# Gate rows copied to all partitions by DMA, in place of TensorE products with a selector

### What does this kernel compute?

```python
# blocks 0 and 1 (block 1 with its own weights, and 2 shared experts)
shared = silu(xf @ w1) * (xf @ w3) @ w2
s = sigmoid(concat([xf, tf]) @ router_W)
topk_idx = top_k(s + router_bias, 2)
s_sel = take_along_axis(s, topk_idx)
gates = where(denom > 1e-9, s_sel / (denom + 1e-9), 1 / 2)
combine = zeros((N, E)).at[arange(N)[:, None], topk_idx].add(gates)
h = gelu(einsum('nc,ech->enh', xf, W1e))
y = einsum('enh,ehc->enc', h, W2e)
x = x + (shared + einsum('ne,enc->nc', combine, y)) / 3      # / 4 in block 1
# block 2
def step(h, z_t):
    gate = sigmoid(h @ Wh.T + z_t @ Wz.T + b)
    return tanh(h * leak + gate * z_t)
x = x + scan(step, cond, x over time)
# block 3
x = x + softmax(q @ k.T / sqrt(8), causal) @ v @ c_proj_w + c_proj_b
```

### Which lines change?

For every chunk but the first (`SPREAD_PE = (0,)`) the gates are turned into 8 rows of fp32 in `grow` (two products add the high and the low fp16 half), and the sync engine's queue sends each row to all partitions of `gall`, two transfers of 128 KB for each of four pairs of experts. `M` then has no part on TensorE and takes no PSUM bank; VectorE waits for the pair's transfers and reads `gall`. `gall` is one buffer for both layers: a pair is sent when the multiply of the layer before it (`spread_before`) has read the old one. `grow` is kept per layer. The planner counts 4.5 us from the gate copy, or from that multiply, to the use. The attention units `S` become one family, taken in one order.

```diff
--- before.py
+++ after.py
@@ -51,6 +51,7 @@
 EAGER = .1
 DENSE = .62
 EARLY = {6: 0, 7: 1}
+SPREAD_PE = (0,)
 CAUSAL_PE = (0,)
 SHIFT = 16.0
 ONES = 120
@@ -126,6 +127,8 @@
         return {"pe": (.0017 * n * min(512 // n, SHARED[key[2]] if key[3] == "s" else E),)}
     if k == "A":
         return {"pe": ((.66, .38, .23, .28)[c],), "dve": (.69 if c != 2 else .55,)}
+    if k == "M" and c not in SPREAD_PE:
+        return {"dve": (.66,)}
     if k == "S":
         return {"pe": (.43 if key[4] == c // 2 and not diagonal(key) else .22,), "act": (.6,)}
     if k == "SC":
@@ -178,7 +181,7 @@
             "SCAN": [(("GATE", t), "act"), (("DECAY", t), "pool"), (("Z", c), "act")], "NEW": [(("SCAN", t), "dve")]}[kind]]
     for key in chain + [u[0] for u in units]:
         family = (key[:3] if key[0] in ("R", "SA", "SB", "E", "M", "GT") else key if key[0] == "Y" else
-                  key[0] if key[0] in ("STEP", "GATE", "SCAN", "NEW", "DECAY") else "P" if key[0] in ("KP", "QP") else key[:2])
+                  key[0] if key[0] in ("S", "STEP", "GATE", "SCAN", "NEW", "DECAY") else "P" if key[0] in ("KP", "QP") else key[:2])
         for eng, parts in costs(key).items():
             for i in range(len(parts)):
                 queues.setdefault((eng, family), []).append((key, i))
@@ -204,6 +207,11 @@
 
     y_of = lambda k: ("Y", k[1], k[2], "e" if k[0] == "M" else "s", k[3])
 
+    def hg_open(key):
+
+        return ((len(hg_users) < NHG or (y_of(hg_users[-NHG]), "pe") in end) and
+                not (key[1] and any((k, next(iter(costs(k)))) not in end for k in earlier(key))))
+
     def start(key, part, eng):
 
         kind, at = key[0], max(free[eng], landed(key))
@@ -218,10 +226,10 @@
                 at = max(at, end[key, e] + .08)
         for k, of, by in needs[key]:
             if by == eng:
-                e = "dve" if of == "dma" else of
+                e = {"dma": "dve", "rows": "act", "left": "dve"}.get(of, of)
                 if (k, e) not in end:
                     return None
-                at = max(at, end[k, e] + (2.3 if of == "dma" else .03 if e == eng else hop))
+                at = max(at, end[k, e] + (2.3 if of == "dma" else 4.5 if of in ("rows", "left") else .03 if e == eng else hop))
         if eng == "pe":
             if key in banked:
                 b = bank()
@@ -233,11 +241,8 @@
                 if m not in end:
                     return None
                 at = max(at, end[m] - .6)
-            if kind in ("M", "SB"):
-                if len(hg_users) >= NHG and (y_of(hg_users[-NHG]), "pe") not in end:
-                    return None
-                if key[1] and any((k, "pe") not in end for k in earlier(key)):
-                    return None
+            if kind in ("M", "SB") and not hg_open(key):
+                return None
             if kind == "SA" and sa_users and (("SB",) + sa_users[-1][1:], "pe") not in end:
                 return None
             if kind == "S" and len(s_users) - av_done[0] >= NPT:
@@ -261,7 +266,12 @@
                 if av not in end:
                     return None
                 at = max(at, end[av] + .08)
-            if kind in ("M", "SB") and hg_at[key] >= NHG:
+            if kind == "M" and "pe" not in mine:
+                if not hg_open(key):
+                    return None
+                if len(hg_users) >= NHG:
+                    at = max(at, end[y_of(hg_users[-NHG]), "pe"] + .08)
+            elif kind in ("M", "SB") and hg_at[key] >= NHG:
                 at = max(at, end[y_of(hg_users[hg_at[key] - NHG]), "pe"] + .08)
             if kind == "SA" and sa_users.index(key):
                 k = (("SB",) + sa_users[sa_users.index(key) - 1][1:], "dve")
@@ -326,15 +336,15 @@
             if kind == "E":
                 hb_at[key] = len(hb_users)
                 hb_users.append(key)
-            if kind in ("M", "SB"):
-                hg_at[key] = len(hg_users)
-                hg_users.append(key)
             if kind == "SA":
                 sa_users.append(key)
             if kind == "S":
                 s_users.append(key)
             if kind == "AV":
                 av_done[0] += 1
+        if kind in ("M", "SB") and eng == next(iter(costs(key))):
+            hg_at[key] = len(hg_users)
+            hg_users.append(key)
         free[eng] = at + parts[part]
         lists[eng].append((key, part if len(parts) > 1 else None))
         if part == len(parts) - 1:
@@ -468,7 +478,7 @@
             add(("RG", c, l), False, (("RC", c, l), "dve", "pool"),
                 *([(("GT", c - 1, l), "pe", "pool")] if c else []))
             add(("GT", c, l), True, (("RG", c, l), "pool", "pe"),
-                *([(("M", c - 1, l, E * CHUNKS[c - 1] * B // 512 - 1), "pe", "pe")] if c else []))
+                *([(("M", c - 1, l, E * CHUNKS[c - 1] * B // 512 - 1), next(iter(costs(("M", c - 1)))), "pe")] if c else []))
 
             f = 512 // n
             fs = min(f, SHARED[l])
@@ -481,7 +491,10 @@
             for i in range(E // f):
                 add(("E", c, l, i), True, *x, *we)
             for i in range(E // f):
-                add(("M", c, l, i), True, (("E", c, l, i), "act", "dve"), (("GT", c, l), "act", "pe"))
+                by_pe = c in SPREAD_PE
+                add(("M", c, l, i), by_pe, (("E", c, l, i), "act", "dve"),
+                    (("GT", c, l), "act", "pe") if by_pe else (("GT", c, l), "rows", "dve"),
+                    *([(("M", *spread_before(c, l), i), "left", "dve")] if not by_pe and spread_before(c, l) else []))
                 add(("Y", c, l, "e", i), False, (("M", c, l, i), "dve", "pe"),
                     *([(("YE", c - 1, l), "dve", "pe")] if c else []))
             last = [("Y", c, l, "e", i) for i in range(E // f)] + [("Y", c, l, "s", i) for i in range(SHARED[l] // fs)]
@@ -517,6 +530,11 @@
     return schedule(units)
 
 
+def spread_before(c, l):
+
+    return None if (c, l) == (len(SPREAD_PE), 0) else (c - 1, 1) if l == 0 else (c, 0)
+
+
 def x_users(c, l):
 
     if c < 0:
@@ -532,7 +550,7 @@
 
 
 def build(nc, x_in, small_in, up_in, down_in, rec_in, att_in, maskr_in, out):
-    lists, nth, bank_of, before, hg_of, hb_of, _ = plan()
+    lists, nth, bank_of, before, hg_of, hb_of, planned = plan()
 
     with ExitStack() as ctx:
         def sb(name, shape, dt=F32):
@@ -572,8 +590,10 @@
         zer2 = sb("zer2", [P, 2, 4])
         gr = sb("gr", [P, 4, E])
         g2 = sb("g2", [P, 2, 4, 2 * E], F16)
-        gt = sb("gt", [P, 2, 512], F16)
+        gt = sb("gt", [P, 2, 256], F16)
         id16 = sb("id16", [P, P], F16)
+        grow = sb("grow", [E, 2, 256])
+        gall = sb("gall", [P, E, 256])
 
         hb = sb("hb", [P, NHB, 512])
         hg = sb("hg", [P, NHG, 512])
@@ -648,6 +668,7 @@
         x_hi = sem("x_hi")
         x_split = sem("x_split")
         gates_made = sem("gates_made")
+        rows_out = [[sem(f"rows_out{l}{i}") for i in range(E // 2)] for l in range(2)]
         pool_link = sem("pool_link")
         consts = sem("consts")
         cond_pe = sem("cond_pe")
@@ -715,7 +736,23 @@
             sp.dma_start(qz[ONES + 1:P].rearrange("p a b g j q -> p (a b g j) q"),
                          crow[ONES + 1:P].rearrange("p (o q) -> p o q", o=1).broadcast_to([P - ONES - 1, 2 * B * G * J, QT])
                          ).then_inc(mask_rows, 16)
-            for kind, *key in sorted(order_of(("MT", "O", "MB"), "dve"), key=lambda k: nth["dve", k]):
+            sent = {k: planned[k, "dve"] for k in order_of(("MT", "O", "MB"), "dve")}
+            for _, c, l in order_of(("GT",), "act"):
+                for i in range(E // 2):
+                    if c not in SPREAD_PE:
+                        sent["GR", c, l, i] = planned[("GT", c, l), "act"]
+                        if spread_before(c, l):
+                            sent["GR", c, l, i] = max(planned[("GT", c, l), "act"], planned[("M", *spread_before(c, l), i), "dve"])
+            for kind, *key in sorted(sent, key=sent.get):
+                if kind == "GR":
+
+                    c, l, i = key
+                    sp.wait_ge(act_done, nth["act", ("GT", c, l)])
+                    if spread_before(c, l):
+                        sp.wait_ge(dve_done, nth["dve", ("M", *spread_before(c, l), i)])
+                    for e in (2 * i, 2 * i + 1):
+                        sp.dma_start(gall[:, e, :], grow[e:e + 1, l, :].rearrange("o (x n) -> o x n", x=1).broadcast_to([1, P, 256])).then_inc(rows_out[l][i], 16)
+                    continue
                 sp.wait_ge(dve_done, nth["dve", (kind, *key)])
                 if kind == "MB":
 
@@ -855,9 +892,13 @@
 
                     _, c, l = key
                     n = CHUNKS[c] * B
-                    if c:
-                        act.wait_ge(pe_done, nth["pe", ("M", c - 1, l, E * CHUNKS[c - 1] * B // 512 - 1)])
-                    nc.scalar.activation(gt[0:2 * E, l, 0:n], hid[bank_of[key]][0:2 * E, 0:n], ACT.Copy).then_inc(act_done, 1)
```

(21 more changed lines are left out.)

### Where does the old version spend its time?

One profiled execution on the slowest core, in us unless ns is written; L12 is line 12 of the kernel. 1 busy time (PEld: TensorE's weight loads), 2 busy tenths in 40 slices (PEclk: granted clock), 3 DMA queues, 4 the chain that ended last, 5 costly groups with the idle time before them and its releaser, 6 DMA issues.

```text
span 478.1 us, 13039 instructions
## 1 busy us (share of the span) xinstructions
PE 442.8 (93%) x4530; PEld 310.0 (65%) x4530; DVE 309.3 (65%) x999; ACT 261.2 (55%) x885; POOL 85.9 (18%) x365
## 2 busy tenths in 40 slices
PE   3999999899999999999998998999998798999984
PEld 2787787667777777776756766566655464656652
DVE  6774666666656556656557665576449978569851
ACT  3552646545646556456474356654777159764461
POOL 7120313221413213213121121211100000000000
PEclk9999999999999999999999999999999999999995
DMA  8400000000000000000000000000000001001000
GB/s 314 149 12 8 6 0 1 3 0 1 3 0 2 2 2 1 1 2 1 1 1 4 1 1 2 1 3 2 2 4 22 2 2 23 6 3 26 2 4 22
DMA packets 11222, 7.70 MB, mean 16 GB/s; under 512 B 8983, under 2 KB 10263, under 8 KB 11159
## 3 DMA queue, kind: packets, MB, share of 16 engines
q1 hardware_dynamic: 10727, 6.61, 4.5%
q10 hardware_dynamic: 432, 0.27, 0.2%
HBM read 5.39 MB, written 1.05 MB: 13 GB/s over the span
## 4 chain that ended last, share of the span: by engine, by line
PE 70%; ACT 13%; DVE 11%; issue 4%; DMA 1%; POOL 0%; ACTq 0%; DVEq 0%
PE ybk L1035 17%; PE cbk L1200 11%; PE hid L1180 7%; PE ybk L1156 6%; DVE cbk L1529 4%; ACT dd L956 4%; ACT hb L882 3%; DVE wm L1443 3%; ACT hs L961 2%; PE hid L1132 2%; PE vbk L1180 2%; PE hid L1084 2%; PE hid L1060 2%; PE hid L1053 1%; PE hid L1021 1%
## 5 line engine op out<-in xcount | busy, mean ns | idle before, releaser
L1529 DVE TENSOR_TENSOR_SCAN cbk<-dd 128x24 f32<-128x24 f32 x256 | 55.7, 218 | 102.3 <-ACT dd L956 98.9
L1200 PEld LDWEIGHTS cbk<-hs,rec 128*128 128x128 f32 x512 | 76.4, 188 | 56.2 <-ACT hs L961 49.1
L1200 PE MATMUL cbk<-hs,rec 128*128 128x8 f32 x512 | 91.5, 251 | 7.7 <-ACT hs L961 3.7
L772 POOL TENSOR_TENSOR dd<-hs,leak 128x8 f32<-128x8 f32 x256 | 55.1, 215 | 233.0 <-ACT hs L961 230.4
L1035 PE MATMUL ybk<-hg,down 128*128 128x256 f32 x352 | 95.8, 398 | 0.5 <-DVE hg L1405 0.2
L961 ACT ACTIVATE hs<-cbk 128x8 f32<-128x8 f32 x256 | 45.3, 177 | 70.5 <-DVE cbk L1529 69.2
L956 ACT ACTIVATE dd<-cbk 128x8 f32<-128x8 f32 x256 | 46.4, 181 | 61.6 <-PE cbk L1200 60.1
L1180 PE MATMUL hid<-xsp,up 128*128 128x256 f16 x528 | 73.1, 277 | 2.4 <-ACT hb L882 0.6
L1035 PEld LDWEIGHTS ybk<-hg,down 128*128 128x128 f32 x352 | 60.7, 191 | 6.3 <-DVE hg L1405 0.9
L1180 PEld LDWEIGHTS hid<-xsp,up 128*128 128x128 f16 x528 | 49.7, 105 | 10.9 <-ACT hb L882 2.9
L1156 PE MATMUL ybk<-hb,vx 128*32 128x64 f32 (+1 forms) x1536 | 38.2, 223 | 2.5 <-ACT hb L947 1.9
(11 more groups left out here) (231 smaller groups left out, 661.0 us busy)
## 6 DMA issues: line engine op xcount, KB each, us to landing
qz<-up_in SPq DMA_DIRECT2D x3, 512.0 KB, 6.8
out_dram<-silu SPq DMA_DIRECT2D x4, 256.0 KB, 2.9
x<-x_in SPq DMA_DIRECT2D x7, 128.0 KB, 8.2
down<-down_in SPq DMA_DIRECT2D x1, 768.0 KB, 8.6
att<-att_in SPq DMA_DIRECT2D x1, 743.0 KB, 9.4
down<-down_in SPq DMA_DIRECT2D x1, 640.0 KB, 6.2
kp<-mrow SPq DMA_DIRECT2D x32, 4.0 KB
qz<-rows SPq DMA_DIRECT2D x32, 2.0 KB, 1.7
```

What stands on the lines that cost most here:

```text
L772: tts(dd[:, t % ZR, 1, :, 2], hs[:, t, :], leak[:, 0:1].broadcast_to([P, B]), ALU.mult).then_inc(decay, 1)
L1200: pe.matmul(cbk[c % 2][:, o:o + B], wh, hs[:, t, :], start=False, stop=True, skip_group_check=True).then_inc(gate_pre, 1)
L1529: nc.vector.tensor_tensor_scan(vps[chunk_of(t) % 2], dd[:, t % ZR, 0].rearrange("p b o -> p (b o)"), dd[:, t % ZR, 1].rearrange("p b o -> ...
```

### What were the times without the change?

| | before |
|---|---|
| median of 3 runs | 479.17 us (478.98 to 481.24) |
| profiled execution, its own time | 479.9 us |
| its span | 478.1 us |
| PE busy | 442.8 us, 93% |
| VectorE (DVE) busy | 309.3 us, 65% |
| ScalarE (ACT) busy | 261.2 us, 55% |
| GpSimd (POOL) busy | 85.9 us, 18% |
| first and last `NEW` (L961) start | 44.1 us, 342.9 us |
| `M` on TensorE (L1021) | 128 products, 18.6 to 295.3 us |
| `M` on VectorE (L1405) | 64 of 673 ns |

### What happened to the run time?

Slower: a run takes 79.5% more time than it did.

The kernel took 861.88 us (median of 4 runs, 859.61 to 864.81), the one before 480.21 us beside it: 1.795 times as long, with an interval of 1.791 to 1.800. The prediction was 472 us.

What follows compares the result with a forecast made beforehand. It took the chain of 256 steps as the bound, with other work in TensorE's gaps. About 12 us freed less 1.5 for transposes, 7 of 10.5 us kept and transfers hidden, gave 472 us, range 462 to 484.

Steps and rivals of the forecast that it cites:

- The recurrence is one chain, and the expert chunks fill TensorE's gaps: From 44.1 to 342.9 us, 256 chained steps of 1.17 us bound the kernel; the expert chunks are bound by TensorE's gaps.
- The removed products: In 14 chunk layers, 112 gate products cost about 12 us of TensorE's gaps, transposes return 1.5; 7 of 10.5 us expected.
- the sum assumes that this is hidden behind the layer's other products: After each gate copy, eight 128 KB transfers were assumed hidden behind the layer's other products, adding no time.
- The rows it went by: Profile rows of transfers in the kernel before: 128 KB landed after 3.3 us and 512 KB after 6.8.
- The way to the other side: At VectorE's multiply, late pairs or the shared buffer hold up the scan: 1 us in each of 14 layers, 486 us; slower 0.24.
- The other half of that rival: One gate buffer for both layers makes layers wait for each other, within the same 1 us a layer, 486 us; slower 0.24.

### Why was the prediction wrong?

The main cause: each gate transfer reads all its 128 packets from the one partition that holds the row, and that partition gave 27.7 GB/s, so that a transfer took 4.73 us and a layer's eight took 37.8; two layers, as many as a chunk has, then need 75.6 us, where a chunk's 32 steps had taken 32 x 1.17 = 37.5. In the kernel after, a chunk came every 86 us (its first multiplies at 119.1, 206.1, 290.8, 376.1, 462.9 and 549.5 us); sixteen transfers in a row took some 70 of them (107 to 177 us, where the core's DMA engines moved 31 GB/s). VectorE waited for the transfers for 377 us. With the same transfers reading a row of each partition's own (weights, so that the gates are left out), the kernel took 492.8 us in place of 861.9. Packets, bytes, queue and buffer were the same there, and the packet counts show 16 DMA engines at work in both. Whether one partition alone sets that pace, or 16 engines reading it at once, stays open.

Step by step:

1. The recurrence is one chain, and the expert chunks fill TensorE's gaps. This held: the change moved the time through that chain.
2. The removed products free some 12 us of TensorE, less 1.5 for more transposes, which brings 7 us of the time. The runs fit this, and the size within their noise: with no transfers at all and the multiply reading a constant, the kernel took 475.2 us beside 480.7 before, 5.5 us less, with 1.5 to 8.2 inside the interval. The experts ended 11 us earlier (286.3 against 297.2 us for the start of the last multiply), the attention's first score product came 15 us earlier, the recurrence did not get shorter, and what lay behind it went from 135.2 to 127.5 us. The change also reorders the attention units, and its part in the 5.5 us is not shown.
3. Of the transfers, "the sum assumes that this is hidden behind the layer's other products". This is the step that failed: the transfers were put at nothing, and they cost 377 us of waits. The rows it went by were loads out of DRAM into 128 partitions, 3.3 us for 128 KB, 6.8 for 512 KB. Those read no single SBUF partition; the size of a transfer was taken for its cost, and what it reads was left out. The same page also had seven loads of 128 KB on the sync queue with a median of 8.2 us to landing, so that size alone did not set the time there either. Eight transfers in a row were not summed either: at 4.73 us each they were 14 x 37.8 = 529 us on a queue, in a recurrence of 299 us, more than other work in it could hide.
4. The way to the other side: late pairs hold up the scan behind the multiply, 1 us in each of 14 layers, 486 us. That wait was the one that came; its term measured 377 / 14 = 27 us a layer, not 1, and why the pairs would be so late was not in it. The other half of that rival, layers that wait for each other over the one gate buffer, showed no cost with fast transfers: with that buffer, each partition's own row as the source and the key rows' transfers moved behind the first gates, the kernel took 475.3 us. With slow transfers no run tried a second buffer.
5. Not foreseen: the first layer's gates stood in the sync queue behind the 32 small transfers of the attention's key rows, 20.6 us of issues. With each partition's own row as the source this was one wait of 17.4 us, and 492.8 against 475.3 us with the 32 sent behind those gates.

In sum, from 480.7 us: 5.5 less for the plan without the products, 17.5 more for the place in the queue (492.8 - 475.3), 369.1 more for the single source partition (861.9 - 492.8), which gives 861.8.

The lower clock of TensorE is a consequence. Between 44 and 86 us it was busy for 5.87 of 42 us and its granted clock was 0.50, the 1.2 GHz level; over the steps the mean was 0.70 and before 1.00. Four expert products took 2.05 us after a wait, where four took 1.11 in the kernel before. No run kept the clock up under the same waits, so its share in the loss stays open. The waits alone are near the whole of it: 377 us of them stand against 861.9 - 475.2 = 387 us over the kernel without transfers. (With half of each row sent it is 146 against 150, with each gate row on eight partitions 69 against 78, on four 160 against 186.)

### What carries over to other kernels?

Price a transfer by what it reads and writes, and not by its size alone: here a row copied from one partition to all took 4.73 us for 128 KB, where 128 partitions gave as much every 0.60 us. Sum the transfers of a stage on their queue before calling them hidden, above all when an engine of the critical chain waits for them in a fixed order. A queue that also carries early, unhurried transfers can hold back the first urgent one: look at what stands ahead of it.

### What did the runs show of the hardware?

- One partition as the source of all 128 packets, read by 16 DMA engines: 27.7 GB/s by the queue time of 128 KB; with only half of each row sent, 65,536 / 2.18 us = 30.1 GB/s. Over a whole burst of 128 KB transfers (107 to 177 us) the core's DMA engines moved 31 GB/s. The Trainium skill, SBUF — State Buffer, section on the DMA port swizzle, gives SBUF 16 ports of 32 B at 850 MHz, 27.2 GB/s for the one port that a partition lies on; the 27.7 is near it, the 30.1 and the 31 a little above it. The same section puts four neighbouring partitions on one port. With each gate row written to four neighbouring partitions they gave 131,072 / 1.85 us = 71 GB/s by the queue time, and 58 over a burst (93 to 126 us), so that limit did not show for them; the measurement decides, and the nearness of the 27.7 may be chance.
- The number of packets fits the number of DMA engines that took part: 144 per transfer (128 and 16) with one source row spread to 128 partitions, 132 with four source partitions in the outermost place of the access pattern and 136 with eight. More source partitions bought with fewer engines were no full gain: with four a transfer took 1.85 us, not a quarter of 4.73, though a packet took only some 0.07 us on its engine, against 0.43 with one source partition (estimates from the queue's share of 16 engines). The 16 engines were busy for 0.25 of a burst there, as if four of them worked all the time.
- A transfer's issue on the sync queue took 0.60 us in the median where each partition gave its own row, also for the small key rows (20.61 us / 32 = 0.64); where one partition gave all packets, the issue itself lasted 4.73 us.
